# A selective scan with a quarter of its weighted sum moved off VectorE, and sigmoids made from one tanh

## The chip, the core and the metric

One core of one Trainium2 chip runs the whole program. The metric is the device time of one execution in microseconds (us). Its engines are TensorE (PE; PEld is its weight load), VectorE (DVE), ScalarE (ACT), GpSimd (POOL) and SyncE (SP), which issues DMAs. Each runs its own list of instructions in order and waits on semaphores that others count up.

## The reference, cut to what matters

```python
def _L0_attn_ref(x, ...):                       # x: (1, 4096, 256)
    h = rmsnorm(x, norm1_w)
    z = einsum('bld,ed->ble', h, in_proj_w)                  # 512 channels
    gate = sigmoid(einsum('bld,ed->ble', h, gate_proj_w))
    z = z * gate
    # selective_scan, 16 states a channel
    dt = softplus(einsum('bld,ed->ble', z, dt_w) + dt_b)
    BC = einsum('bld,nd->bln', z, x_proj_w)                  # Bm, Cm: 16 each
    dA = exp(dt[..., None] * A)
    dBz = (dt * z)[..., None] * Bm[:, :, None, :]
    h = scan of h[t] = dA[t] * h[t-1] + dBz[t]
    y = einsum('bldn,bln->bld', h, Cm) + z * Dp
    x = residual + einsum('ble,de->bld', y, out_proj_w)
    hn = rmsnorm(x, ffn_norm_w)
    ff = einsum(..., silu(hn @ ffn_gate_w) * (hn @ ffn_up_w), ffn_down_w)   # 704 hidden
    return x + ff

x = x + 0.5 * moe(layernorm(x))                 # stage a
x = x + _L0_attn_ref(layernorm(x), ...)         # stage b
x = x + 0.5 * moe(layernorm(x))                 # stage c
```

## The kernel before, in words

The program has three stages, one behind the other: a mixture of experts (a), the scan block (b, function `mamba`), a mixture of experts (c). Only stage b is touched. It cuts the 4096 tokens into 8 chunks of 512 and each chunk into 64 slots, u = 4n + k. In slot u VectorE scans state n for channel block k of 128 channels (`scan`, L1445) over the 512 tokens. Chunks overlap: during chunk c every engine also does the front of chunk c + 1 (norms, projections, gate, dt, softplus) and the back of chunk c - 1 (output projection, second norm, gated feed-forward). The table `AT` gives each such step its slot, and each engine's `slots` loop writes out its instructions slot by slot, so the order on every engine is fixed by hand. Chunk 0's front runs alone ahead of the first scan, and the last chunk's back alone behind the last one.

What one slot u holds:

- ScalarE: the decay of slot u + 1, dA = exp(dt x negA) (`decay`, L1182), into one of two PSUM banks; it waits until the scan that used this bank has ended. Every fourth slot it keeps the last column of the four scans (L1188). Then the steps of the front and of the back that `AT` puts there.
- GpSimd: the product dB = dtz x Bn for slot u + 3 (`input_of_scan`, L1053), into one of four SBUF buffers; then steps of softplus and small ones.
- TensorE: four transposes turn the scanned states of one token tile t of 128 tokens into a PSUM bank (`states`, L1215, slot u - 6), one of two, after the weighing that read this bank before. Then projections.
- VectorE: the scan, steps of the back, and the weighing of slot v = u - 7 (`weigh`, L1460, or L1457 for n = 0): acc[t] += C[t, n] x turned states. The tile is t = v mod 4. Then steps of the front.

The sigmoid of the gate is three passes of ScalarE, exp, ln, exp, with one table that has both functions (L1077), and VectorE multiplies (L1398). The feed-forward's gate does the same for each of its six hidden blocks (L1164, L1171, L1174); ScalarE also copies the up product out of PSUM (L1168), and VectorE multiplies twice (L1432, L1436). Softplus is max(y, 0) + ln(1 + e), e = exp(-|y|), plus what 1 + e lost by rounding: ScalarE makes |y|, max(y, 0), e, ln(1 + e) and 1 + e (L1124 to L1135), VectorE the lost part (L1403), GpSimd the two sums and dt x z (L954 to L962).

Of the kernel before, what the change touches and what calls it, by code (L numbers as in the profile page):

```python
# [779 lines left out]
FFN_WEIGHTS = {"fg_w": [P, DC, F], "fu_w": [P, DC, F], "fd_w": [P, FB - 1, D], "fd_last": [F_LAST, D]}  # L780


def mamba(nc, src, dst, b_rows, w, ffn, const, s_weights):
# [14 lines left out]
    with phase(nc) as new, ExitStack() as ctx:  # L798
# [107 lines left out]
        s_eB = sem("eB")  # L906
        s_lnB = sem("lnB")
        s_sigB = sem("sigB")
        s_up = sem("up")
# [37 lines left out]
        def softplus(eng, g, u, c, q):  # L947

            for b in range(EB):

                n = c * EB + b + 1
                if u == AT["dt_ln"][b]:
                    eng.wait_ge(s_el, n)
                    g.tensor_tensor(dt[:, q, b, :], dt[:, q, b, :], el[:, :], ALU.add).then_inc(s_log, 1)  # L954
                if u == AT["dt_sum"][b]:
                    eng.wait_ge(s_log, n)
                    eng.wait_ge(s_gain, n)
                    g.tensor_tensor(dt[:, q, b, :], dt[:, q, b, :], eo[:, :], ALU.subtract).then_inc(s_dt, 1)
# [609 lines left out]
```

## Time and profile before

| | us |
|---|---|
| median of 3 runs | 2516.98 (2516.44 to 2519.33) |
| the profiled execution's own time | 2518.06 |
| its span, from the first to the last instruction | 2516.3 |
| chunk 0, from its first scan to that of the next chunk | 128.33 |
| chunks 1 to 6, each | 146.35 to 152.36 |
| chunk 7, to its last scan | 128.85 |

The busy time is that of the whole span; the chunks are the stretch in which every engine works on stage b at once. The share of an engine in that stretch is read from a table that cuts the span at each chunk's first scan. A timeline row is one instruction or a few alike in a row: start, length, engine, line, what it writes from what it reads, how many, and in brackets the idle time ahead of it with the instruction that ended it.

### The profile page before, as it was taken

To read this page: it belongs to the slowest core of one execution; us is meant where nothing else is said; L and a number is where in the kernel's file an instruction comes from. 1 tells how busy PE (TensorE), PEld (TensorE's weight loads), DVE (VectorE), ACT (ScalarE), POOL (GpSimd) and SP (SyncE) were. 2 spreads that over 40 slices of the span, in tenths; PEclk is the share of its full clock that TensorE was granted. 3 is DMA by queue.
4 is the path that set the end of the run, shared out by engine and by line. 5 is a ranking of instruction groups with operands and counts; after the bars stand their busy time and mean duration, and the time that the engine had idled before them with its cause. 6 is when DMAs were issued, how large, how long until landed. Compare 5 with 4: busy or idle time off the path is not lost. (4 is left out here: it accounts for less than half of the span.)

```text
span 2516.3 us, 37617 instructions
## 1 busy us (share of the span) xinstructions
PE 2140.0 (85%) x11316; PEld 1587.2 (63%) x11317; DVE 1512.1 (60%) x2254; ACT 1135.9 (45%) x1854; POOL 1337.9 (53%) x1102
## 2 busy tenths in 40 slices
PE   7999999996576787868878787786686999999998
PEld 5558999995243545445454544444354657999997
DVE  4412222222499999998999999999934422222222
ACT  2113444543455574655656465564531113444443
POOL 1174444443268676775867667686501074444443
PEclk9999999998777798998979899998897999999999
DMA  4414232233011101111111111011005413222222
GB/s 167 155 52 142 47 48 48 46 49 71 26 41 40 38 30 43 43 47 35 31 51 30 47 39 47 27 34 48 25 17 167 159 51 96 46 48 48 47 49 36
DMA packets 95582, 145.26 MB, mean 58 GB/s; under 512 B 14657, under 2 KB 70657, under 8 KB 93025
## 3 DMA queue, kind: packets, MB, share of 16 engines
q1 hardware_dynamic: 64032, 106.28, 13.0%
q0 software_dynamic: 31424, 37.53, 9.2%
q8 instruction: 52, 0.85, 0.1%
q14 instruction: 74, 0.60, 0.1%
HBM read 103.12 MB, written 40.65 MB: 57 GB/s over the span
## 5 line engine op out<-in xcount | busy, mean ns | idle before, releaser
L1053 POOL TENSOR_TENSOR b_dB<-b_dtz,b_Bn 128x512 f32<-128x512 f32 x512 | 673.6, 1321 | 321.2 <-DVE b_h L1445 262.4
L1445 DVE TENSOR_TENSOR_SCAN b_h<-b_dA,b_state,b_dB 128x512 f32<-128x512 f32 x512 | 649.3, 1269 | 10.7 <-ACT b_dA L1182 5.2
L1215 PE MATMUL b_pH<-const,b_h 128*128 128x128 f32 x2048 | 356.8, 305 | 272.0 <-DVE b_acc L1460 217.7
L1215 PEld LDWEIGHTS b_pH<-const,b_h 128*128 128x128 f32 x2048 | 258.8, 155 | 455.8 <-issue 199.7
L1182 ACT ACTIVATE b_dA<-b_dt,b_negA 128x512 f32<-128x512 f32 x512 | 352.1, 689 | 430.1 <-DVE b_h L1445 426.1
L1460 DVE SCALAR_TENSOR_TENSOR b_acc<-b_pH,b_C,b_acc 128x512 f32<-128x512 f32 x480 | 349.0, 727 | 23.6 <-PE b_pH L1215 23.4
L339 POOL DMA_INDIRECT x<-a_ys,a_slot_ids x71 | 112.5, 1585 | 150.9 <-DVE a_ys L728 134.4
L339 POOL DMA_INDIRECT out<-c_ys,c_slot_ids x71 | 112.4, 1583 | 150.9 <-DVE c_ys L728 136.4
L390 ACT ACTIVATE c_x_all<-Wc 128x1024 f32 x142 | 149.9, 1057 | 77.0 <-PE c_pU L514 32.9
L390 ACT ACTIVATE a_x_all<-Wa 128x1024 f32 x142 | 149.9, 1057 | 76.9 <-PE a_pU L514 35.3
L523 PE MATMUL a_pY<-Wa,a_hT 128*128 x568 | 134.5, 380 | 0.8 <-DVE a_ys L728 0.8
L523 PE MATMUL c_pY<-Wc,c_hT 128*128 x568 | 134.5, 380 | 0.8 <-DVE c_ys L728 0.8
L1252 PE MATMUL b_pF<-b_z,w_dt_w 128*128 128x512 f32 x256 | 122.5, 606 | 0.4 <-DVE b_C L1406 0.4
L523 PEld LDWEIGHTS a_pY<-Wa,a_hT 128*128 128x128 f32 x568 | 102.4, 190 | 12.2 <-issue 1.2
L523 PEld LDWEIGHTS c_pY<-Wc,c_hT 128*128 128x128 f32 x568 | 102.4, 190 | 12.2 <-issue 1.2
L331 POOL DMA_INDIRECT c_xs<-normed_c,c_slot_ids x71 | 69.4, 978 | 73.0 <-PE c_pC L501 71.1
L331 POOL DMA_INDIRECT a_xs<-normed_a,a_slot_ids x71 | 69.4, 978 | 73.0 <-PE a_pC L501 71.1
L1316 PE MATMUL b_pK<-b_fd_w,b_ff 128*128 128x256 f32 x320 | 88.5, 414 | 2.6 <-DVE b_ff L1436 2.6
L1306 PE MATMUL b_pK<-b_hnT,b_fg_w 128*128 128x512 f32 (+1 forms) x180 | 90.0, 625 | 0.8 <-ACT b_hnT L1157 0.8
L711 DVE TENSOR_TENSOR a_hT<-a_sg,a_pU 128x512 f32<-128x512 f32 x36 | 24.7, 687 | 109.0 <-PE a_pU L514 109.0
L711 DVE TENSOR_TENSOR c_hT<-c_sg,c_pU 128x512 f32<-128x512 f32 x36 | 24.7, 687 | 109.0 <-PE c_pU L514 109.0
L711 DVE TENSOR_TENSOR a_hT<-a_sg,a_pV 128x512 f32<-128x512 f32 x35 | 24.0, 687 | 103.2 <-PE a_pV L514 103.2
(282 smaller groups left out, 4011.0 us busy)
## 6 DMA issues: line engine op xcount, KB each, us to landing
b_Bn<-b_rows SPq DMA_DIRECT2D x128, 256.0 KB, 3.3
Wa<-moe SPq DMA_DIRECT2D x8, 1536.0 KB, 7.4
Wc<-moe SPq DMA_DIRECT2D x8, 1536.0 KB, 6.9
a_x_all<-x SPq DMA_DIRECT2D x16, 256.0 KB, 8.0
normed_a<-a_xnb SPq DMA_DIRECT2D x16, 256.0 KB, 2.1
...
```

Of the source, the lines that this page charges most:

```text
L331: nc.gpsimd.indirect_dma_start(out=xs[:, i % 2, :], out_offset=None, in_=normed, in_offset=bass.IndirectOffsetOnAxis(ap=slot_ids[:, i:i + ...
L339: nc.gpsimd.indirect_dma_start(out=dst, out_offset=bass.IndirectOffsetOnAxis(ap=slot_ids[:, i:i + 1], axis=0), in_=ys[:, i % 2, :], in_off ...
L390: nc.scalar.activation(staged[:, q, half * UP:(half + 1) * UP], Wf[:, bass.ds(e * EXPERT + half * UP, UP)], ACT.Copy).then_inc(R["staged"], 1)
L523: last = nc.tensor.matmul(pY[:, 0:D], hT[:, q, k * P:(k + 1) * P], expert(e, 2 * UP + k * D, D), start=(k == 0), stop=(k == HC - 1))
L1053: g.tensor_tensor(dB[:, u % B_BUFS, :], dtz[:, q, k, :], Bn[:, n % 2, :], ALU.mult).then_inc(s_dB, 1)
L1182: a.activation(dA[u % A_BANKS][:, :], dt[:, q, k, :], ACT.Exp, scale=negA[:, k * N + n:k * N + n + 1]).then_inc(s_dA, 1)
L1215: last = t_.transpose(bank[:, i * P:(i + 1) * P], part, ident)
L1252: last = t_.matmul(pF[DT_BANK[b]][:, :], w["dt_w"][:, d, b * P:(b + 1) * P], z[:, q, d, :], start=(d == 0), stop=(d == EB - 1))
L1306: last = t_.matmul(back_bank(bank, b, alone)[0:m, :], w[name][:, d, b * P:b * P + m], hnT[:, d, :], start=(d == 0), stop=(d == DC - 1))
L1316: last = t_.matmul(pK[t // 2][:, (t % 2) * D:(t % 2 + 1) * D], ff[0:m, b, t * P:(t + 1) * P], rhs, start=(b == 0), stop=(b == FB - 1))
L1445: v_.tensor_tensor_scan(h[:, n % H_BUFS, k, :], dA[u % A_BANKS][:, :], dB[:, u % B_BUFS, :], initial=state[:, n, k:k + 1], op0=ALU.mult, o ...
L1460: v_.scalar_tensor_tensor(acc[:, t, :], pH[v % HT_BANKS][:, :], C_n, acc[:, t, :], op0=ALU.mult, op1=ALU.add).then_inc(s_acc, 1)
```

## The change

1. Weighted sum. The weighings of tile t = 3 (`MAIN`) leave VectorE. ScalarE multiplies the turned states by the column of C (`weigh_aside`): for n = 0 straight into acc, else into one of two buffers `part`. GpSimd adds these to acc one slot later (`add_aside`, `ADD_LAG` = 8). TensorE's turn into a bank and its turn of the sums wait for whoever read or added last.
2. Sigmoids. sigmoid(x) = (1 + tanh(x/2)) / 2. Both norm weights are halved once (`half1`, `half2`), so that all projections of the normed rows come out halved; the factors cancel in z, and the feed-forward's sum is doubled where it is added (`x2`). A gate is now one tanh, and VectorE's product adds 1.
3. The up product is read by VectorE's second product from PSUM; ScalarE's copy is gone.
4. The logarithms of softplus run in pairs of channel blocks (`dt_log` at slots 48 and 57), in place of e; e and 1 + e have two buffers each. GpSimd subtracts the lost part first (`dt_less`), and adds the logarithm after the pair.
5. The table loaded first holds exp and tanh; the logarithm is in another one, and the compiler places the loads.

```diff
-TURN_LAG, SUM_LAG, KEEP_LAG = 6, 7, 1
+TURN_LAG, SUM_LAG, ADD_LAG, KEEP_LAG = 6, 7, 8, 1
...
-    "gate_exp": (18, 22, 26, 31), "gate_ln": (19, 23, 27, 32), "gate_sigmoid": (20, 24, 28, 33),
+    "gate_tanh": (18, 22, 26, 31),
...
-    "dt": (35, 37, 40, 42, 45, 48, 50, 53), "dt_exp": (39, 44, 50, 55), "dt_log": (40, 46, 51, 56),
-    "dt_ln": (42, 47, 53, 58), "dt_low": (42, 47, 53, 58), "dt_sum": (43, 48, 54, 60), "dtz": (44, 49, 55, 60),
+    "dt": (35, 37, 40, 42, 45, 48, 50, 53), "dt_exp": (39, 44, 50, 55), "dt_low": (41, 46, 52, 56), "dt_less": (42, 47, 53, 57),
+    "dt_log": (48, 57), "dt_sum": (49, 50, 58, 59), "dtz": (50, 51, 59, 60),
...
+MAIN = CT - 1
+ADDED = N - 1
...
+            def add_aside(v, c):
+
+                n, t, _, _ = of(c, 0, v)
+                if v < 0:
+                    c = c - 1
+                if t == MAIN and n > 0:
+                    pool.wait_ge(s_aside, c * N + n + 1)
+                    wait(pool, s_added, c * ADDED + n - 1)
+                    g.tensor_tensor(acc[:, t, :], acc[:, t, :], part[:, n % 2, :], ALU.add).then_inc(s_added, 1)
...
-            act.preload_act_table_set("natural_log_exp_and_others")
+            act.preload_act_table_set("exp_and_others")
...
+            a.activation(half1[:, :], w["norm1"][:, :], ACT.Copy, scale=0.5).then_inc(s_neg, 1)
+            a.activation(half2[:, :], w["norm2"][:, :], ACT.Copy, scale=0.5).then_inc(s_neg, 1)
...
+                for i in range(2):
+                    if u == AT["dt_log"][i]:
+
+                        for b in (2 * i, 2 * i + 1):
+                            act.wait_ge(s_gain, c * EB + b + 1)
+                            a.activation(ea[:, b % 2, :], ea[:, b % 2, :], ACT.Ln, bias=1.0).then_inc(s_el, 1)
...
-                    if u == AT["ffn_up_copy"][b]:
-
-                        act.wait_ge(s_fullK[1], c * K_USES + 3 + b)
-                        a.activation(ff[0:m, b, :], back_bank(1, b, alone)[0:m, :], ACT.Copy).then_inc(s_up, 1)
...
+                        a.activation(eB[0:m, :], back_bank(0, b, alone)[0:m, :], ACT.Tanh).then_inc(s_tanh, 1)
...
+            def weigh_aside(v, c, q):
+
+                n, t, q, V = of(c, q, v)
+                if v < 0:
+                    c = c - 1
+                if t < MAIN:
+                    return
+                act.wait_ge(s_ht, V + 1)
+                if n == 0:
+
+                    wait(act, s_yT, c * CT)
+                    to = acc[:, t, :]
+                else:
+                    wait(act, s_added, c * ADDED + n - 2)
+                    to = part[:, n % 2, :]
+                a.activation(to, pH[v % HT_BANKS][:, :], ACT.Copy, scale=C[:, q, t, n:n + 1]).then_inc(s_aside, 1)
...
-                wait(pe, s_acc, V - HT_BANKS + 1)
+                    if t0 < MAIN:
+                        pe.wait_ge(s_acc, c0 * MAIN * N + n0 * MAIN + t0 + 1)
+                    else:
+                        pe.wait_ge(s_aside, c0 * N + n0 + 1)
...
-                        v_.tensor_tensor(z[:, q, b, :], eF[:, :], front_bank(0, b, alone)[:, :], ALU.mult).then_inc(s_z, 1)
+                        v_.scalar_tensor_tensor(z[:, q, b, :], eF[:, :], 1.0, front_bank(0, b, alone)[:, :],
+                                                op0=ALU.add, op1=ALU.mult).then_inc(s_z, 1)
...
-                        v_.tensor_tensor(ff[0:m, b, :], ff[0:m, b, :], eB[0:m, :], ALU.mult).then_inc(s_ff, 1)
+                        v_.tensor_tensor(ff[0:m, b, :], ff[0:m, b, :], back_bank(1, b, alone)[0:m, :], ALU.mult).then_inc(s_ff, 1)
...
             def weigh(v, c, q):
 
                 n, t, q, V = of(c, q, v)
+                if t == MAIN:
+                    return
```

On VectorE, in the loop over the middle chunks, before, from the second hidden block's second product on (b_h is a scan, b_acc a weighing, b_ff the feed-forward's product):

```order
L1440 REGISTER_ALU
L1445 SCALAR_TENSOR_TENSOR b_h<-b_dA,b_state,b_dB 128x512
L1436 TENSOR_TENSOR b_ff<-b_ff,b_eB 128x512
L1460 SCALAR_TENSOR_TENSOR b_acc<-b_pH,b_C,b_acc 128x512
L1405 ISA
L1406 COPY b_C<-b_pF 128x64
L1440 REGISTER_ALU
L91 REGISTER_ALU x2
L1445 SCALAR_TENSOR_TENSOR b_h<-b_dA,b_state,b_dB 128x512
L1460 SCALAR_TENSOR_TENSOR b_acc<-b_pH,b_C,b_acc 128x512
```

The same place now:

```order
L1481 REGISTER_ALU
L1486 SCALAR_TENSOR_TENSOR b_h<-b_dA,b_state,b_dB 128x512
L1477 TENSOR_TENSOR b_ff<-b_ff,b_pK 128x512
L1481 REGISTER_ALU
L1486 SCALAR_TENSOR_TENSOR b_h<-b_dA,b_state,b_dB 128x512
L1503 REGISTER_ALU
L1504 SCALAR_TENSOR_TENSOR b_acc<-b_pH,b_C,b_acc 128x512
L1444 ISA
L1445 COPY b_C<-b_pF 128x64
L1481 REGISTER_ALU
```

Every slot had a weighing behind its scan; now every fourth slot has none, and there one scan stands directly behind another. The second product reads the bank b_pK in place of b_eB.

On ScalarE, before, one logarithm and the steps around it (b_dA is a decay, b_state the kept column, b_ea, b_el and b_eo are e, its logarithm and 1 + e):

```order
L1182 ACTIVATE b_dA<-b_dt,b_negA 128x512
L1124 ACTIVATE b_ea<-b_pF,w_dt_b 128x512
L1125 ACTIVATE b_dt<-b_pF,w_dt_b 128x512
L1127 ACTIVATE b_ea<-b_ea 128x512
L91 REGISTER_ALU
L1182 ACTIVATE b_dA<-b_dt,b_negA 128x512
L1188 ACTIVATE b_state<-b_h 128x4
L1133 ACTIVATE b_el<-b_ea 128x512
L1135 ACTIVATE b_eo<-b_ea 128x512
```

Now, the slot of the first pair of logarithms (slot 48) and what follows:

```order
L1211 ACTIVATE b_state<-b_h 128x4
L1151 ACT_TABLE_LOAD
L1151 ACTIVATE b_ea<-b_ea 128x512 x2
L91 REGISTER_ALU
L1188 ACT_TABLE_LOAD
L1188 ACTIVATE b_dA<-b_dt,b_negA 128x512
L91 REGISTER_ALU
L1188 ACTIVATE b_dA<-b_dt,b_negA 128x512
L91 REGISTER_ALU
L1205 ACTIVATE b_part<-b_pH,b_C 128x512
L1140 ACTIVATE b_ea<-b_pF,w_dt_b 128x512
L1141 ACTIVATE b_dt<-b_pF,w_dt_b 128x512
```

The logarithm stood alone in a slot, with the table that was there; now two stand together between two table loads, and the decay behind them waits for the second load. Two slots later stands the weighing (b_part), ahead of the dt pass of the third block.

On GpSimd, before, the last block's softplus at the end of a chunk (b_dB is the scan's input):

```order
L953 REGISTER_ALU
L954 TENSOR_TENSOR b_dt<-b_dt,b_el 128x512
L91 REGISTER_ALU
L1053 TENSOR_TENSOR b_dB<-b_dtz,b_Bn 128x512
L91 REGISTER_ALU
L1053 TENSOR_TENSOR b_dB<-b_dtz,b_Bn 128x512
L958 TENSOR_TENSOR b_dt<-b_dt,b_eo 128x512
L962 TENSOR_TENSOR b_dtz<-b_dt,b_z 128x512
```

Now, from slot 57 on:

```order
L961 TENSOR_TENSOR b_dt<-b_dt,b_eo 128x512
L91 REGISTER_ALU
L1060 TENSOR_TENSOR b_dB<-b_dtz,b_Bn 128x512
L965 TENSOR_TENSOR b_dt<-b_dt,b_ea 128x512
L91 REGISTER_ALU
L1060 TENSOR_TENSOR b_dB<-b_dtz,b_Bn 128x512
L1068 REGISTER_ALU
L91 REGISTER_ALU
L1070 TENSOR_TENSOR b_acc<-b_acc,b_part 128x512
L969 TENSOR_TENSOR b_dtz<-b_dt,b_z 128x512
L965 TENSOR_TENSOR b_dt<-b_dt,b_ea 128x512
L91 REGISTER_ALU
```

Six instructions other than b_dB stood between slots 53 and 60; now six stand between 57 and 60 alone, with the sums of two blocks close behind one another and an addition of the fourth tile (b_acc<-b_acc,b_part) among them.

## Rows read from the trace of the kernel before

**Rows 1.** The page, busy time and share of the span by engine.

```profile
PE 2140.0 (85%) x11316; PEld 1587.2 (63%) x11317; DVE 1512.1 (60%) x2254; ACT 1135.9 (45%) x1854; POOL 1337.9 (53%) x1102
```

**Rows 2.** Busy time by stretch: us, PE, PEld, DVE, ACT, POOL, clock, DMA.

```profile
678.83:807.16 128.33, 80.09 (x316) 46.48 (x316) 126.56 (x148) 67.82 (x126) 101.29 (x81) 0.78 0.13 37
...
1400.56:1547.59 147.03, 116.22 (x495) 70.57 (x494) 142.65 (x177) 84.84 (x166) 105.53 (x82) 0.93 0.14 40
...
1694.42:1823.27 128.85, 87.55 (x395) 57.74 (x394) 128.23 (x149) 61.73 (x117) 82.54 (x64) 0.85 0.13 37
```

**Rows 3.** The page, costliest groups: busy us, mean ns, idle before.

```profile
L1460 DVE SCALAR_TENSOR_TENSOR b_acc<-b_pH,b_C,b_acc 128x512 f32<-128x512 f32 x480 | 349.0, 727 | 23.6 <-PE b_pH L1215 23.4
```

**Rows 4.** Timeline of VectorE, sixth chunk: start, length, line, operation.

```profile
1461.74 1.26 DVE L1445 TENSOR_TENSOR_SCAN b_h<-b_dA,b_state,b_dB 128x512 f32<-128x512 f32 x1
1462.93 0.72 DVE L1460 SCALAR_TENSOR_TENSOR b_acc<-b_pH,b_C,b_acc 128x512 f32<-128x512 f32 x1
1463.57 0.67 DVE L1398 TENSOR_TENSOR b_z<-b_eF,b_pF 128x512 f32<-128x512 f32 x1
1464.17 1.27 DVE L1445 TENSOR_TENSOR_SCAN b_h<-b_dA,b_state,b_dB 128x512 f32<-128x512 f32 x1
```

**Rows 5.** Timeline of VectorE, same chunk, instructions that waited [idle before <-releaser].

```profile
1438.80 1.28 DVE L1445 TENSOR_TENSOR_SCAN b_h<-b_dA,b_state,b_dB 128x512 f32<-128x512 f32 x1 [0.73 <-ACT b_dA L1182]
...
1445.71 0.75 DVE L1460 SCALAR_TENSOR_TENSOR b_acc<-b_pH,b_C,b_acc 128x512 f32<-128x512 f32 x1 [1.36 <-PE b_pH L1215]
...
1476.08 0.75 DVE L1460 SCALAR_TENSOR_TENSOR b_acc<-b_pH,b_C,b_acc 128x512 f32<-128x512 f32 x1 [0.88 <-PE b_pH L1215]
...
1479.42 0.69 DVE L1398 TENSOR_TENSOR b_z<-b_eF,b_pF 128x512 f32<-128x512 f32 x1 [0.75 <-ACT b_eF L1118]
```

**Rows 6.** Timeline of all engines, same chunk, TensorE and VectorE.

```profile
1497.65 0.60 PE L1215 MATMUL b_pH<-const,b_h 128*128 128x128 f32 x4
...
1498.09 1.88 PE L1306 MATMUL b_pK<-b_hnT,b_fu_w 128*128 128x512 f32 x4
1498.42 0.72 DVE L1460 SCALAR_TENSOR_TENSOR b_acc<-b_pH,b_C,b_acc 128x512 f32<-128x512 f32 x1
...
1499.81 0.60 PE L1215 MATMUL b_pH<-const,b_h 128*128 128x128 f32 x4
```

**Rows 7.** Groups by line and shape, ScalarE, 600 to 1920 us.

```profile
L1104 ACT ACTIVATE b_hT<-b_pF,w_norm 128x512 f32<-128x512 f32 x16 | 11.0, 688 | 20.6 <-PE b_pF L1215 20.6
```

**Rows 8.** Timeline of ScalarE, sixth chunk, a decay and the dt pass.

```profile
1492.59 0.68 ACT L1182 ACTIVATE b_dA<-b_dt,b_negA 128x512 f32<-128x512 f32 x1
1493.20 0.67 ACT L1124 ACTIVATE b_ea<-b_pF,w_dt_b 128x512 f32<-128x512 f32 x1
...
1494.86 0.69 ACT L1182 ACTIVATE b_dA<-b_dt,b_negA 128x512 f32<-128x512 f32 x1
```

**Rows 9.** Timeline of ScalarE, first stage, around a table load.

```profile
87.69 0.60 ACT L369 ACTIVATE a_sg<-a_pH 128x512 f32<-128x512 f32 x1 [6.29 <-PE a_pH L434]
88.30 1.28 ACT L381 ACT_TABLE_LOAD   x1
89.59 0.23 ACT L381 ACTIVATE a_ex<-a_r 128x32 f32<-128x32 f32 x1
```

**Rows 10.** Timeline of GpSimd, sixth chunk, one product and a pair.

```profile
1494.18 1.65 POOL L1053 TENSOR_TENSOR b_dB<-b_dtz,b_Bn 128x512 f32<-128x512 f32 x1 [1.16 <-DVE b_h L1445]
...
1506.94 2.50 POOL L1053 TENSOR_TENSOR b_dB<-b_dtz,b_Bn 128x512 f32<-128x512 f32 x2
```

**Rows 11.** Timeline of VectorE, sixth chunk: L1436, L1403, scans 48 and 63.

```profile
1494.02 0.66 DVE L1436 TENSOR_TENSOR b_ff<-b_ff,b_eB 128x512 f32<-128x512 f32 x1
...
1512.58 1.27 DVE L1445 TENSOR_TENSOR_SCAN b_h<-b_dA,b_state,b_dB 128x512 f32<-128x512 f32 x1
...
1525.38 1.37 DVE L1403 SCALAR_TENSOR_TENSOR b_eo<-b_eo,b_ea 128x512 f32<-128x512 f32 x1
...
1545.76 1.26 DVE L1445 TENSOR_TENSOR_SCAN b_h<-b_dA,b_state,b_dB 128x512 f32<-128x512 f32 x1
```

More of the change, by code:

```diff
@@ L820, in mamba @@
         acc = sb("acc", [P, CT, DI])
+        part = sb("part", [P, 2, DI])
         xa = sb("xa", [P, CT, D])
@@ L882, in mamba @@
         s_hT = sem("hT")
-        s_eF = sem("eF")
-        s_lnF = sem("lnF")
-        s_sigF = sem("sigF")
+        s_gate = sem("gate")
         s_z = sem("z")
@@ L905, in mamba @@
         s_hnT = sem("hnT")
[L906 to L909, printed above, removed]
+        s_tanh = sem("tanh")
         s_gu = sem("gu")
@@ L918, in mamba @@
         s_acc = sem("acc")
+        s_aside = sem("aside")
+        s_added = sem("added")
         block = ctx.enter_context(nc.Block())
@@ L951, in softplus @@
                 n = c * EB + b + 1
-                if u == AT["dt_ln"][b]:
-                    eng.wait_ge(s_el, n)
[L954 to L958, printed above, removed]
+                if u == AT["dt_less"][b]:
+                    eng.wait_ge(s_relu, n)
+                    eng.wait_ge(s_gain, n)
+                    g.tensor_tensor(dt[:, q, b, :], dt[:, q, b, :], eo[:, b % 2, :], ALU.subtract).then_inc(s_less, 1)
+                if u == AT["dt_sum"][b]:
+                    eng.wait_ge(s_less, n)
+                    eng.wait_ge(s_el, n)
+                    g.tensor_tensor(dt[:, q, b, :], dt[:, q, b, :], ea[:, b % 2, :], ALU.add).then_inc(s_dt, 1)
                 if u == AT["dtz"][b]:
@@ L1069, in _ @@
             chunks(pool, slots)
+            for u in range(ADD_LAG):
+                add_aside(UNITS - ADD_LAG + u, CHUNKS - 1)
             for u in range(UNITS):
@@ L1205, in _ @@
             chunks(act, slots)
+            for u in range(SUM_LAG):
+                weigh_aside(UNITS - SUM_LAG + u, CHUNKS - 1, 1)
             for u in range(UNITS):
@@ L1232, in front @@
                             pe.wait_ge(s_hT, DC * (c + 1))
-                            wait(pe, (s_z, s_eF)[bank], c * EB + b - (1 if alone and b else 0))
+                            wait(pe, (s_z, s_gate)[bank], c * EB + b - (1 if alone and b else 0))
                             for d in range(DC):
@@ L1301, in back @@
                             used = c * FB + b - (1 if alone and b else 0)
-                            wait(pe, (s_gu, s_up)[bank], used)
-                            if bank == 0:
-                                wait(pe, s_eB, used)
+                            wait(pe, (s_gu, s_ff)[bank], used)
                             for d in range(DC):
@@ L1402, in front @@
                         dve.wait_ge(s_eo, c * EB + b + 1)
-                        v_.scalar_tensor_tensor(eo[:, :], eo[:, :], 1.0, ea[:, :], op0=ALU.subtract, op1=ALU.subtract).then_inc(s_gain, 1)
+                        v_.scalar_tensor_tensor(eo[:, b % 2, :], eo[:, b % 2, :], 1.0, ea[:, b % 2, :],
+                                                op0=ALU.subtract, op1=ALU.subtract).then_inc(s_gain, 1)
                 if u == AT["C_copy"]:
@@ L1420, in back @@
                         dve.wait_ge(s_fullK[i], c * K_USES + 3 + FB)
-                        v_.tensor_tensor(xb[:, 2 * i:2 * i + 2, :], xb[:, 2 * i:2 * i + 2, :],
-                                         pK[i][:, :].rearrange("p (t d) -> p t d", t=2), ALU.add).then_inc(s_x2, 1)
+                        v_.scalar_tensor_tensor(xb[:, 2 * i:2 * i + 2, :], pK[i][:, :].rearrange("p (t d) -> p t d", t=2), 2.0,
+                                                xb[:, 2 * i:2 * i + 2, :], op0=ALU.mult, op1=ALU.add).then_inc(s_x2, 1)
                 if u == AT["back_mean"]:
```

82 lines of the change are left out of this document (39 added, 43 removed).

## The prediction

> **What bounds the kernel now.** I read the busy shares first, then the busy time by stretch, then VectorE's timeline inside one stretch, then what it waited for there, and last the engines that receive work.
>
> Over the whole span TensorE is the busiest engine [rows 1], but the change touches only the middle of the program, the eight chunks of 512 tokens. The table by stretch cuts at the first scan of each chunk; it shows the first, one of the six alike in the middle, and the last [rows 2]. In the middle chunk VectorE is busy 142.65 of 147.03 us, GpSimd 105.53, ScalarE 84.84, TensorE 116.22. So VectorE sets the pace of the chunks, with 4.4 us of waits in each middle one.
>
> A chunk is 64 slots. In each slot VectorE does one scan and, for the slot 7 back, one weighing; 480 of the 512 weighings are one group at 727 ns [rows 3], the other 32 are the first of their sum and only multiply. What an instruction costs in line is the distance to the next start, not its duration, since neighbours overlap: a weighing takes 1462.93 to 1463.57, 0.64 us (0.72 by duration); a scan 1.19; a tensor_tensor 0.60 [rows 4]. A bare slot is 1.83.
>
> The waits of VectorE are in fixed places [rows 5]: slot 16's scan waits 0.73 for a decay that ScalarE issues behind the two copies of hT; a weighing in slot 18 waits 1.36 and one in slot 31 0.88 for TensorE, which has several products queued there; z of the fourth block waits 0.75 for the third ScalarE pass of its sigmoid.
>
> **The change part by part.**
>
> *Weighings.* One tile in four, 128 of 512, leaves VectorE. 96 lie in the six middle chunks, 14 in the first (its first seven slots weigh nothing), 16 in the last, 2 behind the last scan, where I count nothing. 126 x 0.64 = 80.6 us is the most that can come, 10.2 in each middle chunk. A scan directly behind a scan keeps its 1.19. What is late next, slot by slot:
> - Slots 14, 18 and 30 are among the sixteen that get shorter, and behind each stands one of the waits of [rows 5]. TensorE's queue and the hT chain are as long as before, so VectorE only waits longer there: 3 x 0.64 = 1.9 lost.
> - From slot 33 TensorE runs without a pause. Its turn for the weighing at 1498.42 started at 1497.65 and took 0.60 [rows 6]: 0.17 us of margin. Two slots (34, 38) are shortened ahead of it: 1.28 - 0.17 = 1.1 lost. The bounds are 0, if TensorE starts that stretch earlier, and 1.9 (three slots).
>
> *ScalarE's side.* It gets 16 weighings a chunk. A copy of a PSUM bank with a column as factor takes 0.69 (the nearest row is hT's [rows 7]). It loses 8 passes for the gate, 18 for the hidden blocks, and gets 4 table loads. 84.84 + 16 x 0.69 + 4 x 1.28 - 26 x 0.6 = 85.4 us: far from the bound as a sum. By slot: a decay may start when the scan before last has ended, and the scan after next needs it. In slot 50 stand a decay (0.61 to the next start), a weighing (0.69), Abs, Relu, Exp (1.66 [rows 8]) and the copy (0.55, a third of that); with the next decay's 0.69 this is 4.2 us. The scan is due after a weighing, a slot without one and a full slot, 0.64 + 1.19 + 1.83 = 3.66. 0.55 lost.
>
> *Table loads.* The logarithm now sits in another table than exp and tanh, so that each pair has a load ahead and one behind. The one in the middle of the program's first stage cost 1.28: the instruction before it ended at 88.29, the load ran from 88.30, the next started at 89.59 [rows 9]. In slot 57: decay 0.61, load 1.28, two logarithms 1.1, load 1.28, next decay 0.69 = 4.97. Due is the scan after 0.64 + 0.64 (slot 56), 1.19 + 0.64 + 0.64 (57) and 1.19 + 0.60 (58) = 5.54. The pair fits with 0.6 to spare, so I take nothing. The Trainium skill (ScalarE: Activation LUTs, What ACT_TABLE_LOAD costs) adds a drain, about 2.66 us for each switch, and its rules for kernel authors advise one table that holds exp and ln, which is what the kernel has before. The trace shows no such drain [rows 9], though there ScalarE had long been idle before; by the page's figure the pair would be some 2 us late. That is a rival below, priced from rows.
>
> *GpSimd's side.* 15 additions a chunk. The nearest row is a pair of its products, 2.50 us, 1.25 each [rows 10]: 18.8. Six of its products a chunk took 1.65 beside a tensor_tensor of VectorE (L1436) that reads two SBUF tiles and begins just ahead [rows 10, 11]; that one reads PSUM now: -6 x 0.37 = -2.2. 105.53 + 16.6 = 122 us, still under the chunk. But the work is bunched. From slot 49 to the input of scan 63 its queue holds 24 instructions, 30.0 us. Scan 48 begins at 1512.58 and scan 63 at 1545.76 [rows 11]: from the first one's end 32.0 us. Four weighings (2.56) and one product of the hidden blocks (0.58, now a slot earlier) leave that stretch: 28.9, with slot 50's stall 29.4. 0.6 lost. The bounds are 0, if the lead of three slots that GpSimd has at slot 49 lasts, and 24 x 0.4 = 9.6, if each took 1.65.
>
> *Contention.* The correction at L1403 took 1.37 where a product of GpSimd had begun ahead of it [rows 11], 0.65 above its usual pitch. With GpSimd busy 122 instead of 105 us I count one more of these a chunk, 0.65; the bounds are 0 and four (2.6). The Trainium skill (SBUF — State Buffer, Who interferes with whom) has it as a lock held for a whole instruction, taken by a VectorE instruction with two SBUF inputs; the weighing, the scan and the new products read one of theirs from PSUM. By that rule too the additions cost VectorE nothing but such meetings.
>
> *Sigmoids.* The products that now add 1 are scalar_tensor_tensor, 0.64 for 0.60: 12 a chunk (4 z, 6 gate, 2 x2), 0.5. A tanh is one pass where there were three, so that z's wait of 0.75 goes. That tanh takes as long as exp from PSUM is not shown; between half and double of 0.6 a pass it stays off the path. The up product is read from PSUM, where a bank is held until ff; the copy that freed it before waited for the same product, so nothing, or up to 1 us a chunk.
>
> *The two ends.* Ahead of the first scan the dt pass is as long, with two logarithms and loads at its end instead of four inside; behind the last scan the last tile passes ScalarE and GpSimd (0.69 + 1.25 for 0.72), and the last hidden block loses two passes of 0.6. Nothing, within 3 us.
>
> *The sum.* Middle chunk: 10.2 - 1.9 - 1.1 - 0.55 - 0.6 - 0.65 - 0.5 + 0.75 = 5.7, six of them 34. First: 14 x 0.64 = 9.0 - 0.64 (hT) - 0.55 - 0.6 - 0.65 - 0.2 + 0.75 = 7.1. Last: 10.2 - 0.4 - 1.3 (slot 18, and slot 62 where the closing products queue) = 8.5. Together 49.6. The profiled execution took 2518.06 us, 1.08 above the median of 2516.98: 2468.5 there, 2467 as a median.
>
> **Rivals.**
> - *Nearly all arrives.* TensorE, busier, keeps its higher clock for longer, and the stalls above shrink into the buffers: 80.6 - 4 + 5 = 82 us, 2435. For it: VectorE's share, and a granted clock of 0.93 in the middle chunk and of 0.78 and 0.85 in the first and last, which leaves something to win [rows 2]. Against it: three of the four waits of [rows 5] come from queues that the change does not shorten.
> - *The switch of tables is dearer.* If each of the four a chunk holds ScalarE for another 1.28, a pair comes 2.56 later, 2.0 beyond its slack, 14 times: 28 us, 2495.
> - *GpSimd becomes the bound at the end of a chunk.* If a third of the 24 queued take 1.65, 3.2 more, and one chunk's lag meets the next one's start, about 4.5 in each of seven: 32 us, 2499.
> - *ScalarE blocked behind TensorE: slower.* The weighing stands in ScalarE's queue ahead of the next decay and waits for TensorE's turn. If that comes late, the decay and with it the scan come late, while VectorE's own weighing had stood behind the scan. From 50/126 = 0.40 us a weighing the gain is gone. A product of TensorE ahead of the turn is 1.72 (1498.09 to 1499.81 [rows 6]); if half of them are met by one and the slack takes 0.5, 126 x 0.6 = 76: 2543. Against it: ScalarE has about 1.6 us from the weighing to the next decay's due time.
>
> **How the numbers follow.** Forecast 0.50, full arrival 0.22, tables 0.10, GpSimd 0.10, slower 0.08. The range 2434 to 2508 reaches to both sides' neighbours and leaves the slower case out. This kernel's runs can tell 0.2%, 5 us, from no change. Faster by more than that: the first two, and most of the tables and GpSimd cases (0.16), 0.88; within it 0.04; slower 0.08.
>
> **What would show it.** Middle chunks near 141 us with VectorE busy about 132; scans 1.19 apart in every fourth slot; waits for TensorE in slots 19 and 31 about 0.64 longer; table loads of 1.28 with no idle time of VectorE behind them; a wait for dB of under 1 us at a chunk's end. Wrong: waits of the scan for dA in every fourth slot, GpSimd over 95% of a chunk, or middle chunks of 146 and more.

## The result and the profile after

The changed kernel takes 2512.53 us (median of 20 runs, 2509.59 to 2518.81); the kernel before, in 20 runs beside them, 2520.02 (2515.04 to 2529.54). The ratio is 0.9973, 95% interval 0.9965 to 0.9981: 7.5 us faster, where about 50 were forecast and 2508 was the end of the range. The profiled execution is the longest of the 20, 2518.81 us, 6.3 above the median; what can be seen of that is told below.

The page's busy line of the changed kernel, which answers to [rows 1], and three of its costliest groups (busy us, mean ns of one, idle before and its releaser); the second answers to [rows 3]:

```profile
PE 2151.6 (85%) x11316; PEld 1603.6 (64%) x11317; DVE 1452.3 (58%) x2126; ACT 1146.9 (46%) x1808; POOL 1453.9 (58%) x1222
...
L1486 DVE TENSOR_TENSOR_SCAN b_h<-b_dA,b_state,b_dB 128x512 f32<-128x512 f32 x512 | 643.1, 1268 | 42.3 <-ACT b_dA L1188 33.5
...
L1504 DVE SCALAR_TENSOR_TENSOR b_acc<-b_pH,b_C,b_acc 128x512 f32<-128x512 f32 x360 | 263.4, 732 | 50.9 <-PE b_pH L1242 50.9
...
L1070 POOL TENSOR_TENSOR b_acc<-b_acc,b_part 128x512 f32<-128x512 f32 x120 | 154.8, 1290 | 15.0 <-ACT b_part L1205 15.0
```

VectorE's busy time falls by 59.8 us, not by 80. Of these nearly all come back as waits: ahead of the weighings 50.9 us where [rows 3] has 23.6, ahead of the scans 42.3 where this row of the page of before has 10.7:

```profile
L1445 DVE TENSOR_TENSOR_SCAN b_h<-b_dA,b_state,b_dB 128x512 f32<-128x512 f32 x512 | 649.3, 1269 | 10.7 <-ACT b_dA L1182 5.2
```

That is 27.3 + 31.6 us of new waits, less the 5.0 that z waited for its sigmoid in all, 53.9 against 59.8. The stretch from first to last scan is 5.5 us shorter, and the first scan comes at 682.79 instead of 678.83. By chunk, in the two profiled executions, the first is 1.1 us shorter (7.1 were forecast), the last 4.8 (8.5), and the six middle ones together are 0.3 longer (34 shorter).

Busy time by stretch of the changed kernel, first chunk and the sixth, as in [rows 2]:

```profile
682.79:810.07 127.28, 78.58 (x319) 47.38 (x320) 118.96 (x134) 77.58 (x137) 112.19 (x91) 0.77 0.13 38
1401.88:1548.19 146.31, 118.19 (x492) 72.95 (x491) 134.45 (x161) 86.58 (x159) 119.69 (x97) 0.90 0.14 40
```

The sixth chunk is 0.72 us shorter, and VectorE now has 11.9 us without work in it where it had 4.4. Its waits there, from the timeline (start, length, line, operation, [idle before <-releaser]); they answer to [rows 5]:

```profile
1401.88 1.28 DVE L1486 TENSOR_TENSOR_SCAN b_h<-b_dA,b_state,b_dB 128x512 f32<-128x512 f32 x1 [0.94 <-POOL b_dB L1060]
...
1440.22 1.28 DVE L1486 TENSOR_TENSOR_SCAN b_h<-b_dA,b_state,b_dB 128x512 f32<-128x512 f32 x1 [1.39 <-ACT b_dA L1188]
...
1449.56 0.75 DVE L1504 SCALAR_TENSOR_TENSOR b_acc<-b_pH,b_C,b_acc 128x512 f32<-128x512 f32 x1 [2.34 <-PE b_pH L1242]
...
1462.98 0.75 DVE L1504 SCALAR_TENSOR_TENSOR b_acc<-b_pH,b_C,b_acc 128x512 f32<-128x512 f32 x1 [0.77 <-PE b_pH L1242]
...
1477.42 0.75 DVE L1504 SCALAR_TENSOR_TENSOR b_acc<-b_pH,b_C,b_acc 128x512 f32<-128x512 f32 x1 [1.63 <-PE b_pH L1242]
...
1494.72 0.75 DVE L1504 SCALAR_TENSOR_TENSOR b_acc<-b_pH,b_C,b_acc 128x512 f32<-128x512 f32 x1 [0.83 <-PE b_pH L1242]
...
1521.04 1.28 DVE L1486 TENSOR_TENSOR_SCAN b_h<-b_dA,b_state,b_dB 128x512 f32<-128x512 f32 x1 [1.16 <-ACT b_dA L1188]
...
1537.14 1.28 DVE L1486 TENSOR_TENSOR_SCAN b_h<-b_dA,b_state,b_dB 128x512 f32<-128x512 f32 x1 [0.91 <-ACT b_dA L1188]
...
1545.53 1.28 DVE L1486 TENSOR_TENSOR_SCAN b_h<-b_dA,b_state,b_dB 128x512 f32<-128x512 f32 x1 [1.60 <-ACT b_dA L1188]
...
1548.19 1.28 DVE L1486 TENSOR_TENSOR_SCAN b_h<-b_dA,b_state,b_dB 128x512 f32<-128x512 f32 x1 [0.73 <-ACT b_dA L1188]
```

The waits of the two last rows are put down to ScalarE, but GpSimd is the one that came last. (The first row's 0.94 is the same wait at the end of the chunk before: it lies ahead of the stretch.) Its timeline there has no pause from the addition to the product that the scan at 1545.53 needs, which ends at 1545.43; ScalarE's decay for it had ended at 1545.01, and had itself waited for GpSimd's dt:

```profile
1540.48 1.27 POOL L1070 TENSOR_TENSOR b_acc<-b_acc,b_part 128x512 f32<-128x512 f32 x1
1541.71 1.27 POOL L969 TENSOR_TENSOR b_dtz<-b_dt,b_z 128x512 f32<-128x512 f32 x1
1542.95 1.25 POOL L965 TENSOR_TENSOR b_dt<-b_dt,b_ea 128x512 f32<-128x512 f32 x1
1544.17 1.26 POOL L1060 TENSOR_TENSOR b_dB<-b_dtz,b_Bn 128x512 f32<-128x512 f32 x1
1545.40 1.26 POOL L969 TENSOR_TENSOR b_dtz<-b_dt,b_z 128x512 f32<-128x512 f32 x1
...
1544.32 0.69 ACT L1188 ACTIVATE b_dA<-b_dt,b_negA 128x512 f32<-128x512 f32 x1 [0.77 <-POOL b_dt L965]
```

The rest went into VectorE's own instructions, which shows in no wait. The four passes of the normalisation in slot 3 took 1.91 us before and take 2.91, and ms, the scaling of four columns in slot 7, 0.86 instead of 0.16; ve, which adds a small constant to four variances in slot 1 (L1418), 0.71 instead of 0.17. The timelines of VectorE and GpSimd of the changed kernel at both:

```profile
1411.89 2.91 DVE L1405 TENSOR_SCALAR b_hrow<-b_xf,b_mv,b_rstd 128x256 f32<-128x256 f32 x4
...
1422.00 0.86 DVE L1401 TENSOR_SCALAR b_ms<-b_ssq 128x4 f32<-128x4 f32 x1
...
1411.45 1.27 POOL L1070 TENSOR_TENSOR b_acc<-b_acc,b_part 128x512 f32<-128x512 f32 x1
...
1421.56 1.27 POOL L1070 TENSOR_TENSOR b_acc<-b_acc,b_part 128x512 f32<-128x512 f32 x1
```

The small instruction ends at 1422.86, the addition beside it at 1422.83: VectorE stood through what was left of it. GpSimd's instructions may also follow each other without a gap, and then VectorE can stand through several. In the fourth chunk a low part of the softplus (L1441, what 1 + e lost by rounding), usually 0.68, took 4.34 us: it began at 1224.43 and ended at 1228.77, 0.55 behind the last of the four instructions that ran meanwhile:

```profile
1224.43 4.34 DVE L1441 SCALAR_TENSOR_TENSOR b_eo<-b_eo,b_ea 128x512 f32<-128x512 f32 x1
...
1223.29 1.27 POOL L1070 TENSOR_TENSOR b_acc<-b_acc,b_part 128x512 f32<-128x512 f32 x1
1224.52 1.26 POOL L969 TENSOR_TENSOR b_dtz<-b_dt,b_z 128x512 f32<-128x512 f32 x1
1225.74 2.48 POOL L1060 TENSOR_TENSOR b_dB<-b_dtz,b_Bn 128x512 f32<-128x512 f32 x2
```

It does not always come so: in the sixth chunk the same low part began just as far, 0.09 us, ahead of GpSimd's next instruction (1523.48 and 1523.57), in a train as close, and took 0.68, while that instruction of GpSimd took 1.71. What decides which of the two stands is not shown. There are two long ones in the profiled execution, 4.34 here and 4.53 in the seventh chunk, 7.5 us above the usual together. They would account for its standing 6.3 us above the median; that other executions have fewer of them is not shown.

### The profile page after: what moved, and what is told of

Its sections match the earlier page's. It is cut to its first block and busy times, and to the rows that moved or that the text cites. A ratio compares the mean times of both kernels' runs of the same rounds, so it can differ in the third digit from the quotient of the medians.

```text
span 2517.0 us, 37665 instructions
## 1 busy us (share of the span) xinstructions
PE 2151.6 (85%) x11316; PEld 1603.6 (64%) x11317; DVE 1452.3 (58%) x2126; ACT 1146.9 (46%) x1808; POOL 1453.9 (58%) x1222
## 5 line engine op out<-in xcount | busy, mean ns | idle before, releaser
L1060 POOL TENSOR_TENSOR b_dB<-b_dtz,b_Bn 128x512 f32<-128x512 f32 x512 | 647.6, 1276 | 215.7 <-DVE b_h L1486 156.8
L1486 DVE TENSOR_TENSOR_SCAN b_h<-b_dA,b_state,b_dB 128x512 f32<-128x512 f32 x512 | 643.1, 1268 | 42.3 <-ACT b_dA L1188 33.5
L1242 PEld LDWEIGHTS b_pH<-const,b_h 128*128 128x128 f32 x2048 | 267.6, 157 | 441.3 <-issue 189.0
L1504 DVE SCALAR_TENSOR_TENSOR b_acc<-b_pH,b_C,b_acc 128x512 f32<-128x512 f32 x360 | 263.4, 732 | 50.9 <-PE b_pH L1242 50.9
L1070 POOL TENSOR_TENSOR b_acc<-b_acc,b_part 128x512 f32<-128x512 f32 x120 | 154.8, 1290 | 15.0 <-ACT b_part L1205 15.0
L1205 ACT ACTIVATE b_part<-b_pH,b_C 128x512 f32<-128x512 f32 x120 | 80.7, 673 | 50.1 <-PE b_pH L1242 49.3
```

What stands on the lines that cost most here:

```text
L1060: g.tensor_tensor(dB[:, u % B_BUFS, :], dtz[:, q, k, :], Bn[:, n % 2, :], ALU.mult).then_inc(s_dB, 1)
L1070: g.tensor_tensor(acc[:, t, :], acc[:, t, :], part[:, n % 2, :], ALU.add).then_inc(s_added, 1)
L1242: last = t_.transpose(bank[:, i * P:(i + 1) * P], part, ident)
L1486: v_.tensor_tensor_scan(h[:, n % H_BUFS, k, :], dA[u % A_BANKS][:, :], dB[:, u % B_BUFS, :], initial=state[:, n, k:k + 1], op0=ALU.mult, o ...
L1504: v_.scalar_tensor_tensor(acc[:, t, :], pH[v % HT_BANKS][:, :], C_n, acc[:, t, :], op0=ALU.mult, op1=ALU.add).then_inc(s_acc, 1)
```

## The experiments

Every run below was compared with runs of the kernel before on its own chip, whose medians lay between 2519.40 and 2520.55. Three theories were put up: GpSimd's additions take the gain back (G), ScalarE's queue with its table loads does (S), or TensorE's queue does (P).

### The two halves alone

The first kernel is the kernel before with only the weighings of the last tile moved:

```diff
+            def add_aside(v, c):
...
+                    g.tensor_tensor(acc[:, t, :], acc[:, t, :], part[:, n % 2, :], ALU.add).then_inc(s_added, 1)
...
+                a.activation(to, pH[v % HT_BANKS][:, :], ACT.Copy, scale=C[:, q, t, n:n + 1]).then_inc(s_aside, 1)
```

> The kernel before with only the weighings of the last token tile given to ScalarE and GpSimd; sigmoids, logarithms and table as before. Three theories of where the forecast gain of 47 us went. G (GpSimd): the additions stretch VectorE's SBUF-only instructions (about 2.7 us a chunk, 22 us in the stage) and make GpSimd late at each chunk's end (2.5 to 3 us a chunk). S (ScalarE): the table loads and the dt passes hold the decays back. P (TensorE): slots that were bound by TensorE take up what VectorE frees. G expects 5 to 15 us below the kernel before, as the changed kernel, since the additions are all there. S expects 25 to 30 us below before, since no table is loaded (the two loads of a pair, 2.6 us, twice a chunk, are gone). P expects 5 to 12 us below before, with VectorE's waits for the transposed states at 45 to 55 us as in the changed kernel.

Measured: 2518.77, ratio 1.0002 (0.9992 to 1.0013). No gain at all, though no table is loaded, and VectorE's waits for TensorE are 45 us, as P expected. S falls; G and P, which both began at 5 us, are missed as well. The groups of VectorE in the stretch of the chunks show what is new in this kernel, the last product of the hidden blocks and the low part:

```profile
L1492 DVE TENSOR_TENSOR b_ff<-b_ff,b_eB 128x512 f32<-128x512 f32 (+1 forms) x42 | 39.7, 945 | 0.0
L1459 DVE SCALAR_TENSOR_TENSOR b_eo<-b_eo,b_ea 128x512 f32<-128x512 f32 x29 | 32.2, 1111 | 1.0 <-ACT b_eo L1158 1.0
```

In the same stretch of the kernel before they had means of 684 and 897 ns. The product reads two SBUF tiles in both; with the additions beside it it costs 11 us more in all. In the changed kernel it reads one operand from PSUM and stays at 656.

The second kernel is the changed one with the weighings back on VectorE.

> The changed kernel with the last tile's weighings back on VectorE; tanh, halved weights, the up product from PSUM and the logarithms in pairs stay. G expects no change against before (within 5 us), since what the sigmoids' part saves on VectorE is one wait of 0.75 us a chunk and it pays 3.4 us in the front alone. S expects 8 to 20 us above before: 1 to 2 us a chunk of late decays, and the front. P expects no change, as G.

Measured: 2541.41, ratio 1.0088 (1.0068 to 1.0108): 21 us slower, the way S expected and just above its 8 to 20; G and P did not. But the waits are not S's: before the scans stand 12.6 us, 2 more than before, and before the weighings 28.9, 5 more. What grew is the low part, from 27.9 to 41.3 us in its 32 instructions. The change puts three of the four a slot earlier and the last two slots earlier, 41, 46, 52 and 56 for 42, 47, 53 and 58, and there each of them meets a product of GpSimd. So a third kernel puts the first three back:

```diff
-    "dt_low": (41, 46, 52, 56), "dt_less": (42, 47, 53, 57),
+    "dt_low": (42, 47, 53, 56), "dt_less": (43, 48, 54, 57),
```

> The kernel of the tanh part alone with three of the softplus's low parts on VectorE (and their subtraction on GpSimd) one slot later, at 42, 47 and 53 as in the kernel before, where they took 0.73, 0.73 and 1.37 us instead of 1.33, 1.33 and 1.43. If the 21 us by which the tanh part alone was slower are these collisions with GpSimd (4 x 0.45 a chunk by 8 chunks, 14 us), this kernel is 6 to 11 us faster than that, 10 to 15 above before. If they are TensorE's or ScalarE's, it stays 18 to 22 above before.

Measured: 2523.51, ratio 1.0006 (0.9996 to 1.0016), 18 us below the kernel with the early slots by the medians; more than the 6 to 11 expected, and no different from the kernel before, where 10 to 15 above it were expected. By the two profiles it is 11.5 from one last scan to the other (1841.77 and 1830.22), of which the low parts' own time is 7.5 (41.3 and 33.8). What the rest is made of is not shown. The first low part of the same chunk, first in the kernel with the early slot, then in this one, with GpSimd's product beside it:

```profile
1512.92 1.34 DVE L1385 SCALAR_TENSOR_TENSOR b_eo<-b_eo,b_ea 128x512 f32<-128x512 f32 x1
...
1512.44 1.27 POOL L1051 TENSOR_TENSOR b_dB<-b_dtz,b_Bn 128x512 f32<-128x512 f32 x1 [0.56 <-DVE b_h L1430]
```

```profile
1507.06 0.74 DVE L1385 SCALAR_TENSOR_TENSOR b_eo<-b_eo,b_ea 128x512 f32<-128x512 f32 x1
...
1505.98 1.27 POOL L1051 TENSOR_TENSOR b_dB<-b_dtz,b_Bn 128x512 f32<-128x512 f32 x1 [0.56 <-DVE b_h L1430]
```

In the first it comes 0.48 us after GpSimd's product began and stands through the rest of it; in the second 1.08 after, since a product of the hidden blocks (0.57) stands ahead of it in that slot, and GpSimd is nearly done. In this slot, what stands ahead of the low part decides whether it meets the product. The part of the sigmoids is thus worth nothing by itself here, and costs 21 us with the early slots, most of which is gone with the later ones.

### The additions made small

```diff
-                    g.tensor_tensor(acc[:, t, :], acc[:, t, :], part[:, n % 2, :], ALU.add).then_inc(s_added, 1)
+                    g.tensor_tensor(acc[:, t, 0:1], acc[:, t, 0:1], part[:, n % 2, 0:1], ALU.add).then_inc(s_added, 1)
```

> The changed kernel with GpSimd's addition on one column of 512 only (511 columns of the last tile's sum are left out, every instruction and wait stays). G expects 35 to 45 us below the changed kernel, so about 2470 where that stands at 2512: VectorE's normalise passes go back to 0.56 us, ms to 0.16, and the waits at the chunk's end go. S expects at most 10 us below the changed kernel, since the decays are as late as before. P expects about 15 us: the contention goes, but what VectorE frees appears as waits for TensorE.

Measured: 2484.81, ratio 0.9856 (0.9840 to 0.9873), 35 us below before and 28 below the changed kernel. The 35 to 45 of G are missed by 7, and S and P by more. The additions now take 191 ns; the scans' waits and the stretched instructions shrink, the waits for TensorE (50.8) do not:

```profile
L1486 DVE TENSOR_TENSOR_SCAN b_h<-b_dA,b_state,b_dB 128x512 f32<-128x512 f32 x512 | 643.3, 1270 | 25.9 <-ACT b_dA L1188 19.8 <-POOL b_dB L1060 4.6 <-DVE b_stats L1412 1.1
L1504 DVE SCALAR_TENSOR_TENSOR b_acc<-b_pH,b_C,b_acc 128x512 f32<-128x512 f32 x360 | 263.8, 733 | 50.8 <-PE b_pH L1242 50.4
...
L1405 DVE TENSOR_SCALAR b_hrow<-b_xf,b_mv,b_rstd 128x256 f32<-128x256 f32 x28 | 15.8, 623 | 0.0
...
L1401 DVE TENSOR_SCALAR b_ms<-b_ssq 128x4 f32<-128x4 f32 x15 | 2.5, 165 | 1.6 <-ACT b_sq L1112 1.6
```

Two more kernels part lateness from stretching, by making small only the additions of some states:

```diff
+                    to = 1 if n in (11, 12, 13) else DI
+                    g.tensor_tensor(acc[:, t, 0:to], acc[:, t, 0:to], part[:, n % 2, 0:to], ALU.add).then_inc(s_added, 1)
```

> The changed kernel with GpSimd's addition on one column of 512 for states 11, 12 and 13 alone (the additions in slots 55, 59 and 63, where GpSimd also has the step's sums and products; these columns are left out of the sum). G: GpSimd's lateness at the chunk's end goes, 2.5 us a chunk, and ve's stretching: 15 to 20 us below the changed kernel. If the additions cost mainly by stretching the normalise passes, at most 4 us. P: 5 to 8 us.

Measured: 2494.41, ratio 0.9907 (0.9892 to 0.9923), 18 us below the changed kernel. The waits of 1.60 and 0.73 at the chunk's end are gone from most chunks, while the normalisation stays at 2.91. Not all of the 18 is lateness: the low parts take 28.0 us in all where the profile of the changed kernel has 35.8, and ve 2.1 where it has 4.5.

The same with states 14 and 15:

> The changed kernel with GpSimd's addition on one column of 512 for states 14 and 15 alone (the additions in slots 3 and 7, beside VectorE's normalise pass and ms; these columns are left out). If stretching is the cause: normalise back from 2.9 to 1.9 us and ms from 0.86 to 0.16, 1.7 us a chunk, 10 to 13 us below the changed kernel. If the lateness at the chunk's end is, at most 5 us, since these additions come after it. P: about 5 us.

Measured: 2498.18, ratio 0.9915 (0.9900 to 0.9930), 14 us below the changed kernel; the normalisation takes 2.09, ms 0.15. Both parts are real and of about the size expected, if not cleanly parted. Together they come to 32, a little more than the 28 of all additions.

### The table loads taken away

```diff
-                            a.activation(ea[:, b % 2, :], ea[:, b % 2, :], ACT.Ln, bias=1.0).then_inc(s_el, 1)
+                            a.activation(ea[:, b % 2, :], ea[:, b % 2, :], ACT.Exp).then_inc(s_el, 1)
```

> The changed kernel with the logarithm of the softplus replaced by an exponential, so that no other table is needed and none is loaded (the logarithm is left out of the result). G expects 5 to 10 us below the changed kernel: the front alone gets back four loads of 1.28 us, and the one decay of each chunk that waited behind a pair 0.9. S expects 20 to 30 us below. P expects about 5.

Measured: 2510.91, ratio 0.9958 (0.9941 to 0.9975), 2 us below the changed kernel by the medians, with ratios whose intervals overlap, and 2.4 at the first scan (680.41 for 682.79), which is the front alone. All three theories are missed: G's 5 to 10, P's 5 and S's 20 to 30. In the sixth chunk the wait of 0.91 behind the pair is gone. But the end of that chunk has grown from 1.60 + 0.73 to

```profile
1546.83 1.28 DVE L1486 TENSOR_TENSOR_SCAN b_h<-b_dA,b_state,b_dB 128x512 f32<-128x512 f32 x1 [2.57 <-ACT b_dA L1188]
1549.50 1.28 DVE L1486 TENSOR_TENSOR_SCAN b_h<-b_dA,b_state,b_dB 128x512 f32<-128x512 f32 x1 [0.74 <-ACT b_dA L1188]
```

GpSimd has its burst still to do, whenever VectorE arrives. S had the wait right and its worth wrong.

### Fewer weighings aside

If the additions in slots 59, 63, 3 and 7 cost more than the weighings they replace, it is better to leave those on VectorE:

```diff
-                if t == MAIN and n > 0:
+                if t == MAIN and 0 < n < ASIDE:
...
-                if t == MAIN:
-                    return
+                if t == MAIN and n < ASIDE:
+                    return
```

with ASIDE = 12.

> The changed kernel with the last tile's weighings aside for the first twelve of the 16 states alone; VectorE weighs the last four of each chunk, so that GpSimd's additions in slots 59, 63, 3 and 7 go. G (GpSimd's additions stretch VectorE and make GpSimd late at the chunk's end): per chunk 4 x 0.64 = 2.6 us of weighing come back, but the normalise pass in slot 3 (1.0), ms in slot 7 (0.7) and ve (0.4) are no longer stretched and the wait at the chunk's end goes (2.5): about 2 us a chunk better than the changed kernel, 20 us below before. P (TensorE takes up what is freed): 0 to 8 us worse than the changed kernel, about as before.

Measured: 2503.43 (2494.79 to 2508.56), ratio 0.9940 (0.9926 to 0.9954): 16 us below before, with fewer weighings moved. G expected 20 and missed by 4, P about none.

What the waits for TensorE are worth was then tried with four more states taken back, those whose weighings stand just ahead of the waits:

```diff
-ASIDE = 12
+ASIDE = (0, 3, 4, 6, 8, 9, 10, 11)
```

> The kernel with twelve states aside, less four of them: states 1, 2, 5 and 7, whose weighings stand in slots 14, 18, 30 and 38, where VectorE waits for TensorE's turned states or for the decay behind the hT copies, are back on VectorE. If those waits are set by the other engines (P), the four weighings fill them: waits of 1.39, 2.34, 1.63 and 0.83 us fall by 0.6 each, and the time stays within 3 us of the kernel with twelve aside (15 below before). If VectorE's own time counts there too, 4 x 0.64 x 8 = 20 us come back and it is 5 above before.

Measured: 2504.29, ratio 0.9944 (0.9923 to 0.9964), the same as with twelve. The waits of VectorE in the sixth chunk of this kernel, at the scan behind the hT copies and in slots 18 and 31, are again close to those of [rows 5], and the one of 0.83 in slot 39 is down to 0.17:

```profile
1427.68 1.28 DVE L1494 TENSOR_TENSOR_SCAN b_h<-b_dA,b_state,b_dB 128x512 f32<-128x512 f32 x1 [0.73 <-ACT b_dA L1198]
...
1435.09 0.75 DVE L1519 SCALAR_TENSOR_TENSOR b_acc<-b_pH,b_C,b_acc 128x512 f32<-128x512 f32 x1 [1.36 <-PE b_pH L1253]
...
1465.14 0.75 DVE L1519 SCALAR_TENSOR_TENSOR b_acc<-b_pH,b_C,b_acc 128x512 f32<-128x512 f32 x1 [0.97 <-PE b_pH L1253]
...
1482.44 0.75 DVE L1519 SCALAR_TENSOR_TENSOR b_acc<-b_pH,b_C,b_acc 128x512 f32<-128x512 f32 x1 [0.17 <-PE b_pH L1253]
```

So P is right at these four places, and a weighing moved away from there earns nothing: 4 x 0.64 us a chunk that the change gave to two other engines for no return.

Last, the first low part one slot later (42 for 41), with twelve and with eight states aside:

> The kernel with twelve states aside, with the first of the softplus's low parts on VectorE (and its subtraction on GpSimd) one slot later, 42 for 41, where it took 0.74 us instead of 1.34 in the tanh part alone. G: 0.6 us a chunk, 4 us below the kernel with twelve aside, 20 below before. If such a collision only moves to the next instruction, no change against it.

> Eight states aside and the first low part at slot 42: the two edits together. P and G: their sum, about 4 us below the kernel with eight aside, 18 to 24 below before. Otherwise 0 to 5 above before.

Measured: 2500.89, ratio 0.9924 (0.9908 to 0.9940), and 2503.97, ratio 0.9943 (0.9924 to 0.9961). Neither can be told from its partner with the earlier slot, so the expected gains are not shown. In the middle chunks of the first the low part in slot 42 still takes 1.40 to 1.42 us, not the 0.74 expected: GpSimd's work lies otherwise once it has additions, and in the sixth chunk its product had begun 0.42 us before the low part (1489.16 and 1489.58). Both kernels with twelve aside beat the changed one; 2500.89, 20 us below before, is the best of all that computes everything.

## Why the prediction was wrong

The direction held, and of the time that was forecast to arrive nearly all met something, most of it GpSimd. The places were named, one kind of meeting excepted; their sizes were not. Term by term for a middle chunk (the sixth):

| step of the prediction | forecast us | measured us |
|---|---|---|
| 16 weighings x 0.64 | -10.2 | the slots without one are 1.19, so 0.64 each |
| hT and TensorE in slots 14, 18, 30 | +1.9 | 0.66 + 0.98 + 0.75 = 2.4 |
| TensorE in slots 34, 38 | +1.1 | 0.83, and 0.77 in slot 24 |
| ScalarE's dt pass in slot 50 | +0.55 | 1.16 (0.90 without the table loads) |
| table loads in slot 57 | 0 | 0.91 |
| GpSimd at the chunk's end | +0.6 | 1.60 + 0.73 = 2.3 |
| meetings with GpSimd | +0.65 | normalise 1.0, ms 0.7, ve 0.5: 2.2 |
| scalar_tensor_tensor for tensor_tensor | +0.5 | 0: 657 ns for 655 |
| z's wait | -0.75 | gone |
| sum | -5.7 | -0.4; the chunk itself is 0.7 shorter |

The 0.3 between sum and chunk is about what two meetings of before no longer cost (0.84 to 0.66 us in the last product of the hidden blocks, 3.51 to 3.36 in the four low parts). The two steps that failed are the two on GpSimd. In the sixth chunk they make 3.3 of the 5 us that are missing; the runs with small additions put 18 us of the whole time on the additions at the chunk's end and 14 on those beside the normalisation and ms, where the prediction had 4 for the lateness and 4.5 for the meetings.

*The chunk's end.* The prediction counted a queue of 24 instructions and 30.0 us into a room of 29.4. The instructions were as short as forecast, 1.25 us (means of 1276 and 1290 ns by group), so the rival's cause, a third of them at 1.65, did not come. The queue came out 1.7 us longer: from 1513.73 to 1545.43 GpSimd ran without a pause, 31.7 us with 25 instructions, and two of them took 1.71 and 1.76. The room was also not one that ends with scan 63: the rest of the burst goes on behind it and meets the next chunk's first scan too, so that the lateness was paid twice. The rival *GpSimd becomes the bound* had a lag that meets the next chunk's start, at 4.5 us a chunk, and a chance of 0.10; the 2.3 measured lies between its size and the sum's 0.6.

*The meetings.* The working looked only at one kind, the low part at 1.37 [rows 11], and took it from two SBUF operands. It did not ask which other instructions of VectorE work from SBUF to SBUF: the normalisation, ms and ve, which are tensor_scalars with one tile in and one out. That these meet GpSimd too could be read from the trace of before. Four passes of the normalisation took 1.38 us ahead of the first chunk, where GpSimd had nothing to do, and 2.84 in the sixth, beside two of its instructions:

```profile
626.05 1.38 DVE L1368 TENSOR_SCALAR b_hrow<-b_xf,b_mv,b_rstd 128x256 f32<-128x256 f32 x4 [1.54 <-POOL b_rstd L1030]
...
1450.97 2.84 DVE L1368 TENSOR_SCALAR b_yln<-b_xf,b_mv,b_rstd 128x256 f32<-128x256 f32 x4
...
1450.47 1.27 POOL L1040 TENSOR_TENSOR b_xb<-b_xb,b_xa 128x512 f32<-128x512 f32 x1 [1.47 <-DVE b_xa L1417]
1451.71 1.31 POOL L1053 TENSOR_TENSOR b_dB<-b_dtz,b_Bn 128x512 f32<-128x512 f32 x1
```

The additions of the last states fall in just the slots of the normalisation and of ms; ve, in slot 1, ends at 1408.96, 0.02 behind the last of three products that GpSimd does without a pause there. The Trainium skill (SBUF — State Buffer, Who interferes with whom) has more than the half that the prediction drew on: in their two-port modes copies and tensor_scalars can contend with GpSimd as well, and whoever issues first has the shared pair for the whole instruction, while the other fully blocks. The trace agrees on the first count, with ms, 128x4, at 0.86 for 0.16, while weighings and scalings that read PSUM stay at 732 and 721 ns. On the second it agrees with what VectorE pays beside one instruction; the 4.34 and the 0.68 of the low part, at the same 0.09 us, do not follow from it.

*The waits for TensorE and hT* were the prediction's best step; the run with eight states aside agrees with them as argued, 0.64 a weighing. One was missed (slot 24, 0.77).

*ScalarE.* The wait at the dt pass is twice its 0.55, and 0.90 of it stays in the run without loads. The pair of loads fitted with 0.6 to spare only if ScalarE came to it on time; it came from the dt pass of slot 55, which the working of slot 57 left out. The timeline of ScalarE in the changed kernel:

```profile
1531.49 0.57 ACT L1180 ACTIVATE b_eB<-b_pK 64x512 f32<-64x512 f32 x1
1531.97 0.68 ACT L1188 ACTIVATE b_dA<-b_dt,b_negA 128x512 f32<-128x512 f32 x1
1532.66 1.28 ACT L1151 ACT_TABLE_LOAD   x1
1533.95 1.15 ACT L1151 ACTIVATE b_ea<-b_ea 128x512 f32<-128x512 f32 x2
1535.12 1.28 ACT L1188 ACT_TABLE_LOAD   x1
1536.42 0.69 ACT L1188 ACTIVATE b_dA<-b_dt,b_negA 128x512 f32<-128x512 f32 x1
```

A load costs its 1.28 us and no more, on a busy engine too: the next instruction starts within 0.02. The rival of dearer switches is out. The Trainium skill (ScalarE: Activation LUTs, What ACT_TABLE_LOAD costs) gives about 1.28 for the load, which this trace has, and about as much again for a drain, which this trace does not show.

*The two ends.* Nothing within 3 was forecast; the first scan comes 4.0 later, of which the loads are 2.4 by the run without them. The last scan comes 1.5 earlier, but VectorE's last instruction of the stage only 0.3 (1893.69 for 1893.99), so that 1.2 are lost behind the scans.

*Nearly all arrives* had a clock that would rise; the mean granted clock of the sixth chunk is 0.90 where it was 0.93 [rows 2]. What this adds to the waits for TensorE no run tells apart. *ScalarE blocked behind TensorE* did not happen: the decays wait for the dt pass, the loads and GpSimd.

Not settled: why the run without loads gives 2 us and not the 0.91 a chunk beyond the front (GpSimd's late end would take it, as its rows say, but no run has both away); and why aside alone gains nothing. There the trace has longer instructions of VectorE (product 11.0, normalisation 6.6, low part 6.4, ms 4.9, ve 2.7 us) and longer waits (weighings 21.4, scans 23.6), 77 of the 80 us freed, but no run takes the product's operand away.
